# Fifteen more products on a constant buffer in the prologue of a decoder layer

**Profiler page.** How to read it: one execution, slowest core, us unless ns; L and a number is a source line. 1 busy time by engine, 2 the same in 40 slices (tenths; PEclk the granted TensorE clock), 3 DMA queues, 4 the chain that set the end, 5 groups by cost and what they waited for, 6 DMA issues and landing times.

```text
span 1132.0 us, 17504 instructions
## 1 busy us (share of the span) xinstructions
PE 1115.0 (98%) x6397; PEld 1029.3 (91%) x6397; DVE 899.3 (79%) x1612; ACT 695.9 (61%) x1002; POOL 274.0 (24%) x350
## 2 busy tenths in 40 slices
PE   9899999999999999999999999999999999999996
PEld 7788899999999999999999999999999999999995
DVE  5699887879888787888878878787988878787544
ACT  2455656567565665756566575656657566575753
POOL 3310140322304122140323214032320412223030
PEclk7699999999999999999999999999999999999998
DMA  7100110201112020110202111020111202010100
GB/s 173 49 16 27 34 54 19 70 3 45 42 25 64 10 79 3 45 42 25 64 3 52 35 40 50 25 64 4 45 42 26 63 12 77 3 45 1 28 21 4
DMA packets 29059, 43.22 MB, mean 38 GB/s; under 512 B 9382, under 2 KB 24750, under 8 KB 28846
## 3 DMA queue, kind: packets, MB, share of 16 engines
q1 hardware_dynamic: 28974, 42.10, 13.5%
HBM read 30.97 MB, written 0.92 MB: 28 GB/s over the span
## 4 chain that ended last, share of the span: by engine, by line
PE 95%; DVE 3%; issue 1%; ACT 0%; POOL 0%; DMA 0%; SPq 0%; POOLq 0%; DVEq 0%
PE banks L1169 37%; PE banks L1199 34%; PE banks L998 11%; PE banks L989 4%; PE banks L1039 3%; DVE maxes L740 1%; PE banks L1087 1%; PE banks L1018 1%; DVE maxes L732 1%; PE banks L1070 1%; DVE pr_lo L943 1%; PE banks L1096 1%; PE banks L1077 0%; PE banks L1059 0%; PE banks L1029 0%
## 5 line engine op out<-in xcount | busy, mean ns | idle before, releaser
L681 ACT ACTIVATE pr_hi<-banks 128x800 fp32r<-128x800 f32 x384 | 322.1, 839 | 367.8 <-PE banks L1169 367.8
L732 DVE TENSOR_REDUCE maxes<-banks 128x1 f32<-128x482 f32 x585 | 370.8, 653 | 78.4 <-PE banks L998 74.2
L943 DVE TENSOR_TENSOR pr_lo<-banks,pr_hi 128x800 fp32r<-128x800 f32 x320 | 315.0, 984 | 57.8 <-ACT banks L683 55.7
L683 ACT ACTIVATE banks<-banks 128x800 f32<-128x800 f32 x384 | 320.0, 833 | 0.0
L998 PE MATMUL banks<-cT_hi,q_hi 96*128 96x482 f32 x585 | 223.1, 381 | 0.8 <-DVE maxes L732 0.8
L1169 PE MATMUL banks<-q_hi,cT_hi 97*128 97x400 f32 x768 | 215.9, 362 | 1.0 <-DMA q_hi<-negmaxT 0.7
L1199 PE MATMUL banks<-pr_hi,cN_hi 128*97 128x400 f32 x768 | 214.1, 346 | 0.1
L1169 PE MATMUL banks<-q_hi,cT_lo 96*128 96x400 f32 x768 | 208.7, 353 | 0.0
L1169 PE MATMUL banks<-q_lo,cT_hi 96*128 96x400 f32 x768 | 203.8, 346 | 0.0
L1199 PE MATMUL banks<-pr_lo,cN_hi 128*97 128x400 f32 x704 | 191.2, 345 | 0.0
L1199 PE MATMUL banks<-pr_hi,cN_lo 128*96 128x400 f32 x704 | 190.5, 344 | 0.0
(11 more groups left out here) (124 smaller groups left out, 897.3 us busy)
## 6 DMA issues: line engine op xcount, KB each, us to landing
cT_raw<-in_ctxT SPq DMA_DIRECT2D x16, 568.5 KB, 4.6
cN_raw<-in_ctx SPq DMA_DIRECT2D x16, 528.0 KB
o_st<-o_sb SPq DMA_DIRECT2D x30, 150.0 KB, 2.4
r_st<-rrow SPq DMA_DIRECT2D x30, 150.0 KB, 2.7
o_st<-o_sb SPq DMA_DIRECT2D x30, 100.0 KB, 2.2
r_st<-rrow SPq DMA_DIRECT2D x30, 100.0 KB, 2.7
o_st<-o_sb SPq DMA_DIRECT2D x30, 50.0 KB, 2.0
r_st<-rrow SPq DMA_DIRECT2D x30, 50.0 KB, 2.5
```

What stands on the lines that cost most here:

```text
L681: nc.scalar.activation(pr_hi[:, s % RING, :].rearrange("p (a q) -> p a q", a=2), pair, ACT.Exp, scale=float(DH) ** -0.5).then_inc(hi_done, 1)
L683: nc.scalar.activation(pair, pair, ACT.Exp, scale=float(DH) ** -0.5).then_inc(exp_done, 1)
L732: nc.vector.tensor_reduce(maxes[:, t, p:p + 1], here[:, 0:PW], AX.X, ALU.max).then_inc(misc_free, 1)
L943: nc.vector.tensor_tensor(pr_lo[:, s % RING, :].rearrange("p (a q) -> p a q", a=2), banks[:, slot:slot + 2, 0:BLK], pr_hi[:, s % RING, :]. ...
```

**Old kernel.**

| what | before |
|---|---|
| median of 3 runs | 1132.6 us (1132.2 to 1133.99) |
| the profiled execution, its own time | 1133.83 us |
| span of the profiled execution | 1132.0 us |
| TensorE busy | 1115.0 us (98%) |
| VectorE busy | 899.3 us (79%) |
| ScalarE busy | 695.9 us (61%) |
| GpSimd busy | 274.0 us (24%) |
| mean granted TensorE clock | 0.982 |

**Reference program.**

```python
x = x + _L0_attn_ref(_layernorm(x, axis=-1), L0_attn_wq, L0_attn_wk, L0_attn_wv)
x = x + _L0_xattn_ref(_layernorm(x, axis=-1), ctx_768, L0_xattn_Wq, L0_xattn_Wk, L0_xattn_Wv, L0_xattn_Wo, L0_xattn_bo)
x = x + _L0_ffn_ref(_layernorm(x, axis=-1), L0_ffn_ternary_weight, L0_ffn_bias, L0_ffn_act_scale)
...
# inside the cross-attention
scores = jnp.einsum('bqhd,bkhd->bhqk', q, k) * scale
attn = jax.nn.softmax(scores, axis=-1)
out = jnp.einsum('bhqk,bkhd->bqhd', attn, v).reshape(B, Nq, h * dh)
return out @ Wo + bo
```

**Modification.** Fifteen more products on the constant buffer are issued: one ahead of the first transpose, twelve between the projections of the second sequence and the first `first_max`, and two after the last query fill of the prologue, ahead of the first batch. (The twelve stand in eight places, one or two in each.)

```diff
             pe.wait_ge(busy_s, 1)
-            idle(8)
+            idle(9)
             pe.wait_ge(const_s, 2)
             start("T1", 0)
             idle(4)
@@ -1110,17 +1110,25 @@
             idle(2)
             start("S", 0)
             start("QK", 1)
+            idle(2)
             pe.wait_ge(wqk_in_s, 32)
             m_bank(0)
             start("PT", 0)
+            idle(2)
             start("V", 1)
+            idle(1)
             start("AO", 0)
+            idle(1)
             m_bank(1)
             start("S", 1)
+            idle(1)
             m_bank(2)
+            idle(1)
             start("T2", 0)
+            idle(2)
             start("q", 0, 0)
             m_bank(3)
+            idle(2)
             pe.wait_ge(cThi_done, 2)
             first_max(0)
             pe.wait_ge(m_done, 4)
```

**Effect.** The edit hardly moved the run time (-0.39%).

The kernel with the fifteen products took 1129.24 us, the median of 7 runs (1127.11 to 1129.73), beside 1132.87 us for the kernel before (7 runs, 1131.75 to 1135.32): by the medians 3.6 us less. The ratio is 0.9961 with a 95% interval of 0.9948 to 0.9973. The profiled execution took 1129.73 us by itself, with a span of 1127.9 us, 4.1 us shorter than the span before.

What follows compares the result with a forecast made beforehand. The prediction took TensorE, for much of it at half its clock, to set the end where the change acts; 12.5 - 3.8 - 3, given as some 5.5 us less, made 1127 us, 8 in 10 between 1120 and 1136.

Steps and rivals of the forecast that it cites:

- What made the kernel faster: Ahead of 13.4 us: the denser TensorE stream keeps the clock at 2.4 GHz through most of the 27.3 us slow stretch.
- How much of the slow work would halve: In the slow stretch, about 13.4 to 40.7 us: some 25 us of TensorE's work would halve, 12.5 us less.
- 3.8 us for the added products: Mostly between 10 and 20 us: fifteen added products of 512 columns cost about 3.8 us at the high clock.
- About 3 us of waits that the slow TensorE hides: Waits on VectorE, ScalarE and the loads, hidden by the slow TensorE, would cost about 3 us, an estimate.
- The sum: Over the whole change: 12.5 - 3.8 - 3, given as some 5.5 us less, 1127 us.
- The gain is carried to the end: After the first row nothing is touched, so what is won there is carried to the end.
- The strongest way to the other side: Clock falls at the same place; 5 us of the added products' 7.5 us land on the path: 1137.5 us; slower: 0.20.

**Why the prediction was right in direction and too large in size.**

**What made the kernel faster: right.** The forecast was that a denser stream on TensorE ahead of 13.4 us keeps its clock at 2.4 GHz, and that this is where the time comes from. The measured cause is that. Before, the granted clock fell to 0.50 at 13.4 us and stayed there to 40.7 us; with the change it stayed at 1.00 to 28.1 us, and the path from the first row maxima to the transpose of their result took 8.2 us (20.31 to 28.55) instead of 12.3 us (20.42 to 32.68). With the fifteen products at the same places but 8 columns long instead of 512, the clock fell at 14.4 us and the kernel took 1134.84 us, the gain gone. (Whether the columns do it or the time that they take was not separated.) And of nineteen runs of the unchanged kernel beside it, eighteen had a mean clock of 0.980 to 0.984 and took 1131.9 to 1136.0 us, while one had 0.990 and took 1125.92 us, less than any of the changed kernel's seven. The change does not make the good case faster; it pays for fifteen products to make it the usual one.

**How much of the slow work would halve: the term that was too large.** The forecast let some 25 us of TensorE's slow work halve, for 12.5 us less. In the kernel before, the work from the fall at 13.4 us to the transpose of negmax at 32.68 us took 19.3 us; with the change all of it ran at 1.00, which by halving is about 9.6 us (an estimate). Behind it, the last bank of G and the last queries ran at 0.50 as before, in 7.4 us (28.55 to 35.92; 7.9 before). In the profiled run without the last two products, and in the one with eight more products in TensorE's waits, the clock held there too and the same work took 4.4 us; with the eight products the kernel took 1125.53 us. So the work forecast to halve was there, and 3.0 us of it were missed.

The forecast counted the waits behind a fast TensorE as time, and not that the clock may fall behind them. Ahead of the fall at 28.1 us TensorE had waited for VectorE, and was busy 1.11 of 2.00 us from 26 to 28 us. The waits alone do not decide it: without the last two products the waits were the same (1.07 us the longest, beside 1.08 us), TensorE was busy 0.93 of those 2.00 us, and in the profiled run the clock held to 36.5 us. Where the waits were filled, or shortened by half reductions, it held in all eight runs by their mean clocks (0.993 or 0.994); where they were not, in three of twelve (0.992 or 0.993; the other nine 0.989 or 0.990). The Trainium skill, "TensorE: Matmul & The Clock Gate", section "HAM oscillation — how this bites in real kernels", describes such a pattern for waits on transfers: the clock drops in the wait, and the work after it starts slow. This case bears it out in part: the fall at 28.1 us lies in a wait, but one on VectorE and of 1.08 us (27.5 to 28.55 us), where the Trainium skill has waits of several microseconds.

**3.8 us for the added products: right.** On the path the products on the constant buffer took 5.77 us before (3.78 + 1.49 + 0.50) and 9.74 us after, 4.0 us more with thirteen of the new ones. These used up all that the high clock saves up to the first row maxima, which start at 20.31 instead of 20.42 us. The last two stand beside a wait on VectorE; without them the kernel took 1128.83 us, the same gain.

**About 3 us of waits that the slow TensorE hides: right in kind, about half in size.** VectorE's four reductions took 6.0 us of the path (1.67 + 1.09 + 1.66 + 1.57) where they took none before, but TensorE worked beside them. From the first row maxima to the transpose it was idle for 1.6 us (busy 6.60 of 8.24 us), where it had been idle for 0.1 us (12.16 of 12.26 us), so 1.5 us of waits came up there. Halved in length in the kernel before, the reductions changed nothing clear of noise (1133.68 beside 1133.82 us). Halved in the changed kernel they gave 1125.11 us, but with a clock that then stayed high; against the run without the last two products, whose clock held with the reductions at full length, they are worth 0.8 us of the span (1122.9 beside 1123.7 us).

**The sum.** With these sizes it is 9.6 - 4.0 - 1.5, or 4.1 us at the transpose, which is what the traces show (28.55 beside 32.68 us). The forecast's own terms, 12.5 - 3.8 - 3, make 5.7 us, not 5.5 us; that it came within some 2 us is in part luck, since the waits, put at twice their size, took back a part of what the first term had too much.

**The gain is carried to the end: nearly right.** From 4.6 us at the end of the prologue 4.1 us reach the end of the span. In the first batch the clock stood at 0.50 once more, for 6.8 us in both traces (44.1 to 51.0 us before, 41.7 to 48.6 us after), over other work in each; why 0.4 us went there was not tested.

**The strongest way to the other side**, the clock falling at the same place all the same and 1137.5 us, came up in none of the changed kernel's seven runs: all have mean clocks of 0.989 or more. With the added products 64 columns long it did, in most runs: three of ten took 1126.7 us, with a mean clock of 0.991, and seven 1132.7 to 1136.5 us, with 0.980 to 0.984.

**What to carry to other kernels.**

Where TensorE is busy throughout and still at half its clock, look at what it streams as well as at its busy share: products of many columns on a constant buffer can keep the clock from falling, and may pay for themselves even on the path. Then walk on to the next wait: an engine that was hidden behind the slow TensorE comes onto the path, the clock may fall again behind the wait for it, and products belong there as well. Time such a kernel in many runs, with the mean clock of each beside it.

**What the runs showed of the hardware that was not expected.**

A fully busy TensorE kept the low clock for long: before the change it was busy 4.00 of 4.00 us from 28 to 32 us at 0.50. The Trainium skill, "TensorE: Matmul & The Clock Gate", section "What's actually happening", ties the low clock to an idle array; here the records show an array that counts as busy, and the measurement decides.

The same instructions do not always lose the clock at the same place. Up to 36 us the changed kernel and the one without its last two products have the same work on TensorE; in the profiled runs the clock fell at 28.1 us in the one and at 36.5 us in the other. It first fell at 13.4 us in the kernel before, and at 12.4 us in that kernel with half maxima, where TensorE has the same instructions. The same section of the Trainium skill says that the monitor's window does not start anew with the kernel, so that the point of change varies from run to run. The two pairs agree with a point that varies; what makes it vary, and why a single run lands in one of the two groups of times, 5.9 us and more apart with the same instructions, was not shown.

The granted clock is recorded as 1.00 from the start, but the nine first products on the constant buffer took 4.21 us, 0.47 us each, and two of them near 9.8 us 0.49 us together. By the durations the first microseconds ran at the low clock too.
